# Attention of layers 0, 1 and 3: where the row maximum is taken off and the exponential is taken

### Which function is being tuned?

```python
# layer 0
scores = jnp.einsum('hbqd,hbkd->hbqk', q, k) / scale
weights = jax.nn.softmax(scores - NEG_BIAS * mask.astype(jnp.float32), axis=-1)
out = jnp.einsum('hbqk,hbkd->hbqd', weights, v)
...
# layer 1
scores = jnp.einsum('bhsd,bhtd->bhst', qh, kh) * scale
mask = jnp.triu(jnp.ones((Sq, Sq), dtype=bool), k=0).at[0, 0].set(False)
probs = jax.nn.softmax(jnp.where(mask, -jnp.inf, scores), axis=-1)
out = jnp.einsum('bhst,bhtd->bhsd', probs, vh)
...
# layer 3
attn = jnp.einsum('bhqd,bhkd->bhqk', q, k) + attn_bias
oup = jnp.einsum('bhqk,bhkd->bhqd', jax.nn.softmax(attn, axis=-1), v)
...
x = x + jnp.tanh(g_xattn[i]) * (out @ Wo + bo)   # no Wo in layer 0
```

### What does the change do?

The maximum is no longer taken off inside the exponential. For each head, GpSimd or ScalarE (a fixed list by layer) subtracts it in SBUF, in place; GpSimd's differences and ScalarE's have opposite signs. TensorE transposes the differences, and ScalarE takes the exponential of all of a head's columns at once, from PSUM, and writes the operand of the value product. The values are padded with 16 columns of ones, so that the product also gives the row sums. The result of a batch is copied out, transposed back, divided, and, in layers 1 and 3, transposed once more for the output projection. In layer 1 the second half of the keys is left out for the first tile of queries, where the mask covers it. The score rows get eight buffers for four; the transposes get two banks of PSUM in place of four. GpSimd's split is spread over steps 1 to 10 of its loop, between its subtractions.

```diff
-RS = 4
+RS = 8
...
+        qgate = sb("qgate", [P, TT])
+        Srow = sb("Srow", [P, RS, TPB, SEQ])
+        Pb = Srow[:, RS - PS:RS, :, :]
         PTb = sb("PTb", [P, TS, TPB, SEQ])
-        nmax = sb("nmax", [P, PS, TPB])
+        nmax = sb("nmax", [P, RS, TPB])
         rsum = sb("rsum", [P, BATCH, TPB, NH])
         rrec = sb("rrec", [P, TPB, NH])
...
+        Vpad = ACC[:, :, :].rearrange("p t d -> p (t d)")[:, 2048:4096].rearrange("p (r k h w) -> p r k h w", r=2, k=TPB,
+                                                                                  h=NH)
+        OTs = arena[:, 16384:17408].rearrange("p (g t) -> p g t", g=QUAD)
+        YT = arena[:, 17408:17920].rearrange("p (c t) -> p c t", c=DC)
...
+        DIFF_ACT = {0: (1, 3, 6, 8, 10, 13, 15), 1: (0, 2, 4, 6, 8, 10, 12, 14), 3: (1, 3, 6, 8, 10, 13, 15)}
...
+        def keys_of(layer, qt):
+            return P if layer == 1 and qt == 0 else SEQ
+        def width(layer):
+            return SEQ + P if layer == 1 else 2 * SEQ
+        def diffed(eng, layer, b, k):
...
+        def split_pool(pool, layer, b, n):
...
+            left = src[w][:, :, bs(b)] if i == 0 else R[:, w]
+            if n == 0:
+                pool.wait_ge(parts_out, b * 32 + nth[layer] * 32 * BATCH)
+                pool.sem_inc(waited_pool, 1)
+            elif n >= 2:
+                pool.wait_ge(split_done, b * 10 + (sb + n - 1))
+                pool.sem_inc(waited_pool, 1)
+            if n % 4 < 2:
+                pool.tensor_copy(S3[:, w, i], left).then_inc(split_done, 1)
+            else:
+                pool.tensor_tensor(R[:, w], left, S3[:, w, i], ALU.subtract).then_inc(split_done, 1)
...
-                ins = dve.tensor_tensor_reduce(Ssb[:, k % RS, qt, :], psum[:, SBANK[k % 2], qt * SEQ:(qt + 1) * SEQ],
-                                               biasL[:, qt, :], -1.0, 3.0e38, ALU.add, ALU.min,
-                                               nmax[:, k % PS, qt:qt + 1])
+                n = keys_of(layer, qt)
+                ins = dve.tensor_tensor_reduce(Srow[:, k % RS, qt, 0:n], psum[:, k % 2, qt * SEQ:qt * SEQ + n],
+                                               biasL[:, qt, 0:n], -1.0, 3.0e38, ALU.add, ALU.min,
+                                               nmax[:, k % RS, qt:qt + 1])
...
+        def diff_pool(pool, layer, b, k):
+            s = att[layer]
+            b, k = b + k // NH, k % NH
+            pool.wait_ge(s.sm, b * NH + k + 1)
+            pool.sem_inc(waited_pool, 1)
+            for qt in range(TPB):
+                x = Srow[:, k % RS, qt, 0:keys_of(layer, qt)]
+                ins = pool.tensor_scalar(x, x, nmax[:, k % RS, qt:qt + 1], None, ALU.subtract)
+            ins.then_inc(s.dp, 1)
+        def diff_act(act, layer, b, k):
+            s = att[layer]
+            b, k = b + k // NH, k % NH
+            act.wait_ge(s.sm, b * NH + k + 1)
+            for qt in range(TPB):
+                x = Srow[:, k % RS, qt, 0:keys_of(layer, qt)]
+                ins = act.activation(x, x, ACT.Identity, bias=nmax[:, k % RS, qt:qt + 1], scale=-1.0)
+            ins.then_inc(s.da, 1)
+        def trans_pe(pe, layer, b, k):
+            s = att[layer]
+            b, k = b + k // NH, k % NH
+            diffed(pe, layer, b, k)
+            reached(pe, s.p, b, NH, k - 1)
+            at = 0
+            for kt in range(TPB):
+                for qt in range(TPB):
+                    if kt * P >= keys_of(layer, qt):
+                        continue
+                    mm = pe.transpose(psum[:, 2 + k % 2, at:at + P], Srow[:, k % RS, qt, kt * P:(kt + 1) * P],
+                                      ident[:, :])
+                    at += P
+            mm.then_inc(s.t, 1)
+        def expt_act(act, layer, b, k):
+            s = att[layer]
+            b, k = b + k // NH, k % NH
+            act.wait_ge(s.t, b * NH + k + 1)
+            if k % QUAD == 0:
+                reached(act, s.av, b, QUAD, k // QUAD - 1)
+            n = width(layer)
+            act.activation(PTb[:, k % TS, :, :].rearrange("p a t -> p (a t)")[:, 0:n], psum[:, 2 + k % 2, 0:n], ACT.Exp,
+                           scale=1.0 if k in DIFF_ACT[layer] else -1.0).then_inc(s.p, 1)
...
-        def pv_pe(pe, layer, b, g):
+        def pv_pe(pe, layer, b, r, g):
             s = att[layer]
-            for by_act in (False, True):
-                copied(pe, layer, b, max(k for k in range(QUAD * g, QUAD * (g + 1)) if (k in ACT_COPIES) == by_act))
+            pe.wait_ge(s.p, b * NH + QUAD * g + QUAD)
             if g == 0:
-                pe.wait_ge(s.v, b + 1)
-                pe.wait_ge(s.on, b + 1)
-            m, n = g // 2, g % 2
+                pe.wait_ge(s.v, b * TPB + TPB)
+            if g % 2 == 0:
+                reached(pe, s.oc, b, 2, g // 2 - 1)
             for kt in range(TPB):
                 for j in range(QUAD):
                     k = QUAD * g + j
-                    mm = pe.matmul(psum[32 * j:32 * j + 32, 4, m * SEQ:(m + 1) * SEQ], Vpad[:, kt, HEADS[k], :],
-                                   PTb[:, k % TS, kt, :], start=(n == 0 and kt == 0),
-                                   stop=(n == 1 and kt == TPB - 1))
+                    q0 = P if layer == 1 and kt else 0
+                    p0 = 2 * P if kt else 0
+                    mm = pe.matmul(psum[32 * j:32 * j + 32, 4 + g // 2, g % 2 * SEQ + q0:g % 2 * SEQ + SEQ],
+                                   Vpad[:, r, kt, k, :],
+                                   PTb[:, k % TS, :, :].rearrange("p a t -> p (a t)")[:, p0:p0 + SEQ - q0],
+                                   start=(kt == 0), stop=(kt == TPB - 1), skip_group_check=True)
             mm.then_inc(s.av, 1)
+        def ocopy_act(act, layer, b, half):
+            s = att[layer]
+            act.wait_ge(s.av, b * QUAD + 2 * (half + 1))
+            reached(act, s.ot, b, 1, 0)
+            act.activation(OTs[:, 2 * half:2 * half + 2, :], psum[:, 4 + half, :].rearrange("p (g t) -> p g t", g=2),
+                           ACT.Copy).then_inc(s.oc, 1)
+        def otrans_pe(pe, layer, b):
+            s = att[layer]
+            pe.wait_ge(s.oc, b * 2 + 2)
+            reached(pe, s.fin if layer else s.yn, b, 1, 0)
+            for qt in range(TPB):
+                for g in range(QUAD):
+                    mm = pe.transpose(psum[:, 6 + qt, g * P:(g + 1) * P], OTs[:, g, qt * P:(qt + 1) * P], ident[:, :])
+            mm.then_inc(s.ot, 1)
+        def oview(lo, n):
+            return psum[:, 6:8, :].rearrange("p q (h w) -> p q h w", w=32)[:, :, :, lo:lo + n]
+        def ynorm_dve(dve, layer, b):
+            s = att[layer]
+            dve.wait_ge(s.ot, b + 1)
+            steps_ = 1 if layer else 2
+            dve.reciprocal(rrec[:, :, :].unsqueeze(3), oview(16, 1)).then_inc(s.rr, 1)
+            dve.wait_ge(s.rr, b * steps_ + 1)
+            if not layer:
+                dve.tensor_tensor(rrec[:, :, :], rrec[:, :, :],
+                                  qgate[:, bs(b, TPB)].unsqueeze(2).broadcast_to([P, TPB, NH]), ALU.mult
+                                  ).then_inc(s.rr, 1)
+                dve.wait_ge(s.rr, b * steps_ + 2)
+            for qt in range(TPB):
+                ins = dve.tensor_tensor(xtmp[:, qt, :].rearrange("p (h w) -> p h w", w=16), oview(0, 16)[:, qt],
+                                        rrec[:, qt, :].unsqueeze(2).broadcast_to([P, NH, 16]), ALU.mult)
+            ins.then_inc(s.yn, 1)
+        def ytrans_pe(pe, layer, b):
+            s = att[layer]
+            pe.wait_ge(s.yn, b + 1)
+            for c in range(DC):
+                for qt in range(TPB):
+                    mm = pe.transpose(psum[:, 7, c * SEQ + qt * P:c * SEQ + (qt + 1) * P], xtmp[:, qt, c * P:(c + 1) * P],
+                                      ident[:, :])
+            mm.then_inc(s.yt, 1)
+        def ycopy_act(act, layer, b):
+            s = att[layer]
+            act.wait_ge(s.yt, b + 1)
+            reached(act, s.wo, b, 1, 0)
+            act.activation(YT[:, :, :], psum[:, 7, :].rearrange("p (c t) -> p c t", c=DC), ACT.Copy).then_inc(s.yc, 1)
...
-        def pcopy_act(act, layer, b, k):
-            s = att[layer]
-            act.wait_ge(s.t, b * NH + k + 1 + PS)
-            act.wait_ge(s.av, b * QUAD + k // QUAD + 1)
-            act.activation(PTb[:, k % TS, :, :], psum[:, tbank(layer, k), :].rearrange("p (k q) -> p k q", k=TPB), ACT.Copy
-                           ).then_inc(act_copied, 1)
...
-        def recip_dve(dve, layer, b):
...
-        def widen_act(act, layer, b):
...
-        def spread_pe(pe, layer, b):
...
-        def spread_act(act, layer, b):
...
-        def onorm_dve(dve, layer, b):
...
         def final_pe(pe, layer, b):
+            pe.wait_ge(s.yc, b + 1)
+            pe.wait_ge(ld_wo, 16 if layer == 1 else 32)
+                    mm = pe.matmul(psum[:, 6, qt * D:(qt + 1) * D], YT[:, c, qt * P:(qt + 1) * P], Wo[:, c, :],
+                                   start=(c == 0), stop=(c == DC - 1))
...
```

(226 more changed lines are left out.)

74 lines of the change are left out of this document (11 added, 63 removed).

### What did one profiled run look like?

One profiled execution on the slowest core, in us unless ns is written; L12 is line 12 of the kernel. 1 busy time (PEld: TensorE's weight loads), 2 busy tenths in 40 slices (PEclk: granted clock), 3 DMA queues, 4 the chain that ended last, 5 costly groups with the idle time before them and its releaser, 6 DMA issues.

```text
span 2879.5 us, 42119 instructions
## 1 busy us (share of the span) xinstructions
PE 2360.3 (82%) x12748; PEld 1730.7 (60%) x12748; DVE 1207.5 (42%) x3600; ACT 1093.2 (38%) x3165; POOL 474.9 (16%) x682
## 2 busy tenths in 40 slices
PE   3757588699999993998898699999996688629993
PEld 2544355555777772666666476678884265518882
DVE  5867688621111114454555521110004588712222
ACT  3966398511111111544454321122222299502220
POOL 2321142040000004000000021000005043041104
PEclk7989799799999996999999889999998899859996
DMA  7661376020444434000000021035552275025553
GB/s 145 112 123 57 56 112 96 31 97 35 153 153 160 169 130 132 1 1 1 1 0 1 20 96 54 5 111 192 191 188 70 41 125 99 0 107 201 182 199 121
DMA packets 134399, 271.45 MB, mean 94 GB/s; under 512 B 14096, under 2 KB 118588, under 8 KB 125696
## 3 DMA queue, kind: packets, MB, share of 16 engines
q1 hardware_dynamic: 115840, 117.65, 19.0%
q0 software_dynamic: 18432, 152.33, 14.2%
HBM read 214.04 MB, written 56.36 MB: 94 GB/s over the span
## 4 chain that ended last, share of the span: by engine, by line
PE 67%; DVE 11%; issue 7%; ACT 7%; DMA 5%; POOL 2%; SPq 1%; DVEq 0%; ACTq 0%; POOLq 0%
PE psum L1629 18%; PE psum L1640 11%; PE psum L1444 7%; PE psum L1458 6%; PE psum L530 4%; ACT Pb L520 4%; PE psum L576 3%; PE psum L945 2%; DVE Ssb L507 2%; PE psum L990 2%; DMA arena<-yrows,Pb 2%; PE psum L1057 2%; PE psum L490 2%; PE psum L1005 2%; DVE PTb L561 2%
## 5 line engine op out<-in xcount | busy, mean ns | idle before, releaser
L1629 PE MATMUL psum<-arena 128*128 128x256 f32 (+1 forms) x2400 | 539.1, 383 | 6.1 <-DMA arena<-in_f3r,Pb 4.2
L1629 PEld LDWEIGHTS psum<-arena 128*128 128x128 f32 (+1 forms) x2400 | 440.0, 187 | 96.5 <-issue 23.2
L520 ACT ACTIVATE Pb<-Ssb,nmax 128x256 f32<-128x256 f32 x768 | 380.8, 498 | 138.0 <-DVE nmax L507 131.4
L1640 PE MATMUL psum<-arena 128*128 128x256 f32 x1504 | 348.2, 384 | 0.0
L507 DVE CUSTOM_DVE_ANT_0 Ssb<-psum,biasL 128x256 f32<-128x256 f32 x768 | 284.9, 418 | 95.1 <-PE psum L490 63.3
L530 PE MATMUL psum<-ident,Pb 128*128 128x128 f32 x2048 | 321.3, 281 | 1.3 <-ACT Pb L520 1.1
L1640 PEld LDWEIGHTS psum<-arena 128*128 128x128 f32 x1504 | 275.4, 190 | 54.5 <-issue 22.3
L1695 DVE TENSOR_TENSOR arena<-arena,psum 128x256 f32<-128x256 f32 x224 | 94.1, 420 | 503.3 <-ACT arena L1673 503.3
L561 DVE COPY PTb<-psum 128x512 f32<-128x512 f32 x368 | 252.0, 685 | 84.5 <-PE psum L530 84.5
L530 PEld LDWEIGHTS psum<-ident,Pb 128*128 128x128 f32 x2048 | 243.8, 144 | 50.1 <-issue 34.1
L490 PE MATMUL psum<-arena 96*128 96x256 bf16 x768 | 154.9, 285 | 127.8 <-DMA arena<-parts 66.4
(11 more groups left out here) (254 smaller groups left out, 2883.9 us busy)
## 6 DMA issues: line engine op xcount, KB each, us to landing
arena<-parts SPq DMA_DIRECT2D x288, 128.0 KB, 5.9
arena<-xrows SPq DMA_DIRECT2D x64, 256.0 KB, 2.8
yrows<-arena SPq DMA_DIRECT2D x64, 256.0 KB, 2.1
parts<-HT SPq DMA_DIRECT2D x32, 384.0 KB, 3.3
parts<-arena SPq DMA_DIRECT2D x16, 384.0 KB, 3.2
xrows<-arena SPq DMA_DIRECT2D x1, 5888.0 KB, 24.7
arena<-in_f2s SPq DMA_DIRECT2D x2, 2180.0 KB, 11.7
arena<-in_w SPq DMA_DIRECT2D x6, 512.0 KB, 3.6
```

The lines of the kernel that those rows point to most:

```text
L520: ins = act.activation(Pb[:, k % PS, qt, :], src, ACT.Exp, bias=nmax[:, k % PS, qt:qt + 1], scale=sc, accum_out=acc)
L1629: mm = pe.matmul(psum[0:w, bank + n % 2, 0:GT], wv[:, kc, k * P:k * P + w], XT[:, s, kc, :], start=(kc == 0), stop=(kc == DC - 1))
L1640: mm = pe.matmul(psum[:, 4 + s, t * D:(t + 1) * D], hidT[0:w, k, t * P:(t + 1) * P], d[0:w, k, :], start=(k == 0), stop=(k == nf - 1))
```

### What were the times without the change?

| | before |
|---|---|
| time, median of 3 runs | 2880.86 us (2876.86 to 2886.87) |
| profiled execution: its own time / span in the trace | 2881.27 / 2879.5 us |
| busy: TensorE, weight load | 2360.3 (82%), 1730.7 (60%) |
| busy: VectorE, ScalarE, GpSimd | 1207.5 (42%), 1093.2 (38%), 474.9 (16%) |
| mean granted TensorE clock | 0.924 |
| exponentials of the touched layers (L520) | 768, 380.8 us |
| maxima (L507) | 768, 284.9 us |
| copies of the transposes on VectorE (L561, layer 2 among them) | 368, 252.0 us |
| transposes (L530, layer 2 among them) | 2048, 321.3 us |

### Faster or slower?

Run time went up by 1.3%.

The changed kernel takes 2916.54 us (median of 4 runs, 2915.46 to 2919.65), beside 2878.86 us for the kernel before in the runs next to it: ratio 1.0134, 95% interval 1.0102 to 1.0166. It is 1.3% slower; 2775 us had been forecast. The profiled execution spans 2913.7 us, 34.2 us more than before.

The account below looks back on a forecast made before the run. No single engine was to bind: all four meet near 18 us a batch. Savings of 52 (layer 1), 30 (layer 3) and 30 (layer 0) make 112, about 105 after alternation: 2775 us, 8 in 10 between 2728 and 2832.

Parts of the forecast that it names:

- What the change removes: Copies after the transposes, 0.69 us on VectorE and 0.58 on ScalarE, go away because the exponential reads PSUM directly.
- ScalarE's new prices: Per batch on ScalarE: 16 exponentials of 512 columns at 0.58 us, 14 subtractions of at most 0.50; with three copies, 18 us.
- GpSimd's term: GpSimd per batch: split 8.3 us plus 18 subtractions at 0.31 to 0.58 each, 14 to 19 us; value copies near 1 more.
- The way to slower: GpSimd's subtractions at 0.90 us, queued with the split: 25.2 us a batch, layers 0 and 3; 35 us lost, 2910 us; chance 0.07.
- Layer 3 at 19 us: Layer 3's batches would take 19 us, with all engines meeting near 18, saving 8 x 3.8 = 30 us.
- the 105 forecast: Whole-kernel saving: layers 1, 3 and 0 sum to 112 us, about 105 after losses to alternation between four equally loaded engines.
- Layer 1 at 16.5 us: Layer 1's batches fall from 23.0 to 16.5 us, a quarter of each head's keys falling away; saves 52 us.
- Layer 0's excess of 22 us: Layer 0 takes 206 us, 22 above layer 1; that excess was left standing, and the layer saves another 30 us.

### Why was the prediction wrong?

The main cause: GpSimd's subtraction, a tensor-scalar (one tensor, and one number for each partition), costs 0.92 us for 128x256 numbers, and with it GpSimd's queue sets the pace: in layer 3, 18 subtractions, the ten operations of the split and two copies of values make 25.7 us of work in batches of 26 us, where a batch took 22.6 us before. Written as a tensor-tensor with the maximum repeated along the row, the subtraction costs 0.61 us, and the kernel takes 2830.27 us in place of 2916.54; with half of GpSimd's subtractions on VectorE it takes 2828.72.

- **What the change removes** was right: VectorE and ScalarE lost 136 and 120 us, and neither binds afterwards. ScalarE's new prices were right too: 0.60 us for the exponential of 512 columns (0.58 forecast), 0.50 for a subtraction (at most 0.50 forecast).
- **The step that failed** is GpSimd's term. A subtraction was taken to cost between half a cast and half a tensor-tensor row, 0.31 to 0.58 us, which with the split made 14 to 19 us a batch. It measured 0.92 us each and 24.9 us on the same count. The assumption that a one-input operation lies between two other forms on that engine had no row of the trace under it. The Trainium skill's "GPSIMD Engine Reference", section "Engine selection", says of one-input operations that they are "roughly line-rate" on this engine; the 0.92 us here, beside 0.38 for the same subtraction on VectorE, disagree for a scalar per partition, and the measurement decides. The Trainium skill's "GPSIMD Engine Reference", section "Elementwise — side-by-side cycle accounting", gives 4497 ns for a tensor-tensor of 2048 columns; scaled to 256 that is an estimate of 0.56 us, and the 0.61 measured comes near.
- **The way to slower** was named with the right mechanism, one queue for subtractions and split, and nearly the right prices: 0.90 us each and 25.2 us a batch, beside 0.92 and 25.7 measured. Its weight was wrong: it was given 0.07. That its time, 2910 us, comes so near to the measured 2916.54 is in part luck: its own 35 us on top of 2881 make 2916, and the true losses were other ones. Layer 3's loop lost 27 us and layer 0's batches about 31, while layer 0 won back about 24 by two stops of the old kernel that did not come again, layer 1 won 7, and some 9 were lost outside the loops.
- **Layer 3 at 19 us** failed as well, and not by GpSimd alone. Even with the subtraction at 0.61 us, near the highest guess, the kernel saves some 46 us (ratio 0.9839) and not the 105 forecast, and half of that is layer 0's stops. Layer 3 saves nothing: a batch in which GpSimd has no split, and is busy for 11.7 us, still takes 22.3 us, where it took 22.6 before. TensorE is busy for 19.2 us of it, a little more than the 18.4 before the change, and waits for 3.1. The forecast had every engine near 18 us and added 1; that is about 3 us x 8 batches too little. That TensorE's work and waits hold this pace is argued from the trace, not tried.
- **Layer 1 at 16.5 us** came out at 21.6, GpSimd again: of 80 us it was busy for 79. With the cheaper subtraction it took 18.5. The layer still gained 7 us.
- **Layer 0's excess of 22 us**, which was left standing, went away: two stops of about 12 us at the loop's turn do not occur after. That hid most of what layer 0's batches lost (22 to 26.5 us). With the cheaper subtraction its batches come every 21.6 us, about as before, so that nearly all of the 26 us that its loop then gains are those stops. In the trace VectorE starts again about 2 us after a packet of instructions lands, which points to a late load of its program; why the stops went is open.
- **Latency** had a smaller part. One more step between maximum and transpose, all else as changed, brought 25 us (2891.07), while GpSimd's waits for maxima fell by 23; it did not bring the kernel under the time before. In the end the change loses by GpSimd's price first and by its short lag second.

### What carries over to other kernels?

Before work is moved to an idle engine, price the very form of instruction there. Half of another form's row is a guess: here 0.34 us beyond the highest guess, 18 times a batch, made 6 us. Add up the whole queue of the engine that receives the work, for the stage and not for the program (28% busy overall was 95% in layer 3's loop), and compare with the pace that is to be reached. And when all engines are to meet at one pace, leave room for the waits of the engine with the fixed order and the most partners: TensorE ended 2 to 3 us above its 19.2 us of work here.

### What was not expected of the hardware?

On GpSimd a one-input subtraction with a scalar per partition was slower than the two-input one: 0.94 us against 0.62 for 128x256 float32 numbers, 0.60 against 0.40 for 128x128. From the one width to the other that is 2.6 ns and 1.7 ns for each further column. The same subtraction of 128x256 numbers took 0.38 us on VectorE and 0.50 on ScalarE.
